# One block for a whole vision tower with routed experts: embedding, tower, tiles and last sum without phases between them

## The chip, the cores and the metric

The kernel runs on one core of a Trainium2 chip. The metric is the device time of one execution in microseconds (us). The times shown are those of three runs and of one profiled execution. TensorE (PE) multiplies matrices, and loads its weights beside it (PEld); VectorE (DVE), ScalarE (ACT) and GpSimd (POOL) work on rows in SBUF; SyncE (SP), ScalarE and GpSimd also issue DMAs. Each engine takes its instructions strictly in the written order and waits on semaphores.

## The reference

64 images of 3 x 96 x 96 become 64 x 37 tokens of 256 numbers: 36 patches each (768 numbers, layer norm, a 768 x 256 product, layer norm, positions) and a class token. Two layers follow, each adding to its input:

```
h = tokens(x)
h = h + attention0(norm(h))     # 16 heads, rotary, causal
h = h + ffn0(norm(h))           # ternary weights, quantised inputs, depthwise convolution, silu
h = h + attention1(norm(h))     # 16 heads, relative bias
h = h + experts(norm(h))        # 16 experts, best 2 of each token: gelu(x W1 + b1) W2 + b2, weighted; plus norm(h)
```

`experts` takes a softmax over 16 logits per token, keeps the two largest, scales them to sum to 1, and sums the two experts' outputs with these weights. The output is 64 x 37 x 256 numbers in float32, 2.42 MB.

## The kernel before

The program is three calls of `phase` (line 121). Each makes its semaphores, runs its blocks (a block ends with all engines waiting for each other), and clears the semaphores in a block of its own on GpSimd (line 131).

**`setup_embed`** (line 307) loads the constants and makes the tokens in six blocks of 384 patches, in two contexts of their own (three iterations). A block goes: load x (L514, SP), squares (L550, ACT), 36 products with the folded weights (L577, TensorE), the first half of the squares added to the second (`pair`, L609, GpSimd), 18 products for their sums (L584), then a chain between VectorE and GpSimd: variance (L647 to L655), power (L614), scale (L662), statistics (L667 to L675), power, normalise (L681, L685), positions (L623, GpSimd). SP then stores the block in some 13 pieces (L534) into `tokens_d`. VectorE rounds the ternary weights of the feed-forward part in four pieces (L455 to L462) between the blocks. Each context has one buffer for x, so the next load waits for the context's products.

**`tower`** (line 708) takes 16 groups of 8 images in two streams, a and b, four passes each: `project0`, `attend0`, `ffn`, `project1`, `attend1`. On each engine the steps of a and b, and of a routing stream c, are put in one order by a string of letters (`ORDER`, line 85; `interleave`, line 113). A pass begins with the load of h (L802), statistics (L839), and a power on GpSimd (L1089 to L1096), the normalising on ACT (L1155), transposes on TensorE (L1270) and four projections (L1277). At its end come the logits (L1464, L1004) and the stores of base and of the normalised rows (L808, L810). The routing (`route_vector`, line 210) works on batches of columns: batch 0 is the first three passes, batch 1 stream a's last group. It finds the two experts of each token and their places, and GpSimd scatters one tag per token and choice, one DMA per column and choice (L302: 36 + 6).

**`experts`** (line 1487) begins with batch 2, stream b's last group: VectorE from L233 on, then six scatters. VectorE works out which tile of 128 pairs belongs to which expert (L1692 to L1715), GpSimd gathers the tags of 52 tiles (L1564), and the tile loop runs: gather 128 rows (L1557), transpose (L1608), first layer (L1617), gelu (L1655), second layer (L1630), bias (L1751), weight (L1663), scatter to `weighted_d` (L1575). SP loads the experts' weights from the start of the phase, 512 KB at a time (L1544, L1547); they lie where the tower's tensors lay. In a second block of this phase the last stage runs: per group of 8 images two loads from `weighted_d` (L1774, SP and ACT) on 99 partitions with three rows of 1 KB each, two additions to `base` (L1789), and two stores (L1801, L1804). It loads into the space of the experts' first weights.

Of the kernel before, what the change touches and what calls it, by code (L numbers as in the profile page):

```python
# [22 lines left out]
F32 = mybir.dt.float32  # L23
BF16 = mybir.dt.bfloat16
# [27 lines left out]
J = 3  # L52
# [5 lines left out]
EITERS = EBLOCKS // CTX  # L58
POSITIONS = 3
# [18 lines left out]
BR = 3 * T  # L78


class Bag:
# [5 lines left out]
        "abbbabbbbaaabaabaababbbaaabbbaaabbaabbaababbbabaaababbbabbabbabaabbaabababaabbabbbaaaaaabaaaabbb"  # L87
        "aaabbbaabbaabbaaaabaabbbabbaaabaaaaaabbbbbbbbbaaabbbaaabbbaabbaabbbaaaababbbabaaabaabababbaaabba"
        "babaabbabaaabbbbbbabbbbaaabbbaaabbaabbaabbbbabbaaaababbabbbbbbbaaaaaaaaabbbaaabbbaaabbaabbaababb"
        "babaaababbabaabaabaabaaababababbaabaaabbbbbbababbbaabbbaaabbaabbaababbbabaaababacbbababbbbaaaaba"  # L90
        "ababbbaaabbbaaabbaacbbaabcaccbbbabaaababbbabbaabaabaabbcabbabaaabaababaaacbbccbaaaabaaacbbbaabbb"
        "aabbabbaaababbbaccbccccccccb"),
    "gpsimd": (
        "ababbbbaabaababaabaaabaababababbbbababbbbabaabbbbabaaaaabaababbabaaabbabaabbbabaaccbccccbcccaccc"
        "cccccccccccccccccccccacaccbbcccccc"),
    "scalar": (
        "ababbabbabaabababbabaabbbaaabbbaaabbaabababbbbaabbaabbbbaabaabaaaabbbbababbaaaaaabaababbaaabbbaa"
        "abbaababbaaabaaabaabbbbbbbaabbaaabbbaaabbbaaabbbbabaababaaaabbaabaabbbaaabbabbbbaaaabaabbabbbbba"
        "babbaabbbaaabbbabbaabaabbbabbbababaabaaaabaabbbaaabbbaaabbbaaabbaabababbbaabaabaabaabbaaaabbbbaa"
        "aaababaabbbbbbbbbaaabbbaaabbbaaabbaababbabaabaabbcabbaababababbaabbbaaabbbaaabbaabababbbbaabbaab"  # L100
        "abaaabbbabaaaaaaaababaabbbbabbaaaaabbbaaabbbaabbbabbaabcbb"),
    "tensor": (
        "abaabbbbbbaaabbaaabababbabababbaaabbbaababbabaababbabaababbabaababaabbbbabaabbabaabaaabbbabbaaba"
        "abbbbabaaaaaababaabbaaabbbaaabbabaababbabaaababaaabababbbbabaabaaaabaabbaabbbbbbabbababaabbabaab"
        "bbaaabbabaababbabababbbababaaabababbaaaaabbbbbababaabbaaaababbabbaaaababbbbbbababbabbabaaabbbaab"
        "abbabaababbbababbbababaaaababbabbbbabbabbabaaaaaaaabababbaababbaaabbbaababbabaababbabaababbabaab"
        "abaabbbbbaaaaababbaabaaaabaabbababaaaababbbbbabbabbabbbaaabbbaababbabaababbabaababbabaababaabbab"
        "aabbbabaabaabbabaabaabbbbaababbaaabbbaababbabaababbabaababbabaababaabbbbbaaababaaaabbabababaabac"
        "abaaaaabababababaaabbbaabbabbbaaaabbabaababbabaababbababbbbababbcb"),
# [36 lines left out]
def build(nc, d, out):  # L146
    h0 = nc.dram_tensor("tokens_d", (B * T + P, D), F32, kind="Internal").ap()
    base_d = nc.dram_tensor("base_d", (COLS, R, D), F32, kind="Internal").ap()
    xn_d = nc.dram_tensor("xn_d", (XROWS + P, D), F32, kind="Internal").ap()
    tags_d = nc.dram_tensor("tags_d", (TAGS, TAG), F32, kind="Internal").ap()  # L150
    weighted_d = nc.dram_tensor("weighted_d", (2 * XROWS + BUCKETS * P, D), F32, kind="Internal").ap()
    with ExitStack() as ctx:
# [8 lines left out]
        most = max(n for lo, n in BATCHES)  # L161
        r.pr, r.pr2, r.ta, r.tb = (sb("route_" + n, [R, most, E]) for n in ("probs", "rest", "a", "b"))
        r.oh = [sb(f"choice{n}", [R, most, E]) for n in range(2)]
        r.both = sb("both", [R, most, E], BF16)
        r.red, r.m1, r.m2, r.top = (sb("route_" + n, [R, most]) for n in ("red", "m1", "m2", "top"))
# [5 lines left out]
        k.logits = sb("logits", [R, COLS, E])  # L171
        k.ps = ctx.enter_context(nc.psum_tensor("ps", [P, 8, 512], F32))
        with ExitStack() as tower_ctx:
            def sbt(name, shape, dt=F32):
                return tower_ctx.enter_context(nc.sbuf_tensor(name, shape, dt))
            k.half = sbt("half", [P, J])
            k.attn = []
            for l in range(2):
                a = Bag()
                a.w = sbt(f"attn_w{l}", [P, 4, 2, D])  # L180
                a.qb, a.kb, a.vb = (sbt(f"attn_{n}b{l}", [P, 2]) for n in "qkv")
                a.ob = sbt(f"attn_ob{l}", [P, D])
                a.bias = sbt(f"score_bias{l}", [BR, 2, HT // 2], BF16)
                a.vbm = sbt(f"attn_vbm{l}", [P, 2, GH])
                k.attn.append(a)
            k.rot = sbt("rot", [P, P])
            k.cos, k.sin = sbt("cos", [P, T]), sbt("sin", [P, T])
            k.head_mask = sbt("head_mask", [P, QH])
            k.value_mask = sbt("value_mask", [GK, H])
            k.feat_mask = sbt("feat_mask", [P, 2, GH])  # L190
            k.ident3 = sbt("ident3", [BR, PR], BF16)
            k.eps3, k.minus3 = sbt("eps3", [P, J]), sbt("minus3", [P, J])
            k.w1 = sbt("w1", [P, 2, FH], BF16)
# [113 lines left out]
def setup_embed(nc, ctx, sem, d, k, h0, xn_d, tags_d, weighted_d):  # L307
# [201 lines left out]
    with nc.Block() as block:  # L509
        @block.sync  # L510
        def _(sp):
# [6 lines left out]
            for c in cs:  # L518
                load(c, 0)
# [1400 lines left out]
```

## Time and profile before

| | us |
|---|---|
| median of three runs | 1114.75 (1112.47 to 1116.2) |
| the profiled execution | 1111.69 |
| its span, first to last instruction | 1109.3 |
| TensorE, VectorE, ScalarE, GpSimd busy | 814.1, 689.0, 453.0, 306.1 |

The profile is of one execution. Its times in the views count from the span's first instruction. In a timeline a line is one instruction or several alike merged: start, length, engine, line, operation, what it writes and reads, and in brackets how long the engine had been idle and what ended that. In a table of stretches each engine has its busy time and its number of instructions; then the granted TensorE clock as a share of full speed, the mean busy share of the 16 DMA engines, and what they moved.

### The profile page before, as it was taken

To read this page: it belongs to the slowest core of one execution; us is meant where nothing else is said; L and a number is where in the kernel's file an instruction comes from. 1 tells how busy PE (TensorE), PEld (TensorE's weight loads), DVE (VectorE), ACT (ScalarE), POOL (GpSimd) and SP (SyncE) were. 2 spreads that over 40 slices of the span, in tenths; PEclk is the share of its full clock that TensorE was granted. 3 is DMA by queue.
4 is the path that set the end of the run, shared out by engine and by line. 5 is a ranking of instruction groups with operands and counts; after the bars stand their busy time and mean duration, and the time that the engine had idled before them with its cause. 6 is when DMAs were issued, how large, how long until landed. Compare 5 with 4: busy or idle time off the path is not lost. (4 is left out here: it accounts for less than half of the span.)

```text
span 1109.3 us, 18384 instructions
## 1 busy us (share of the span) xinstructions
PE 814.1 (73%) x6591; PEld 671.1 (60%) x6591; DVE 689.0 (62%) x1526; ACT 453.0 (41%) x1030; POOL 306.1 (28%) x374
## 2 busy tenths in 40 slices
PE   7576487379997379997379889448941899999940
PEld 6565266267766267766267767346731798999930
DVE  2678286978495977496877468886745333333315
ACT  1211244735544736554636544444420343444410
POOL 1344221020331010331010240106752454555410
PEclk9688599679999669999669889758965899999975
DMA  8641100000010000020000010000017894222217
GB/s 284 191 133 29 37 23 2 0 1 2 23 45 1 1 1 1 2 66 2 1 1 2 12 34 1 1 1 1 3 44 233 284 291 154 73 72 73 71 37 252
DMA packets 54774, 68.88 MB, mean 62 GB/s; under 512 B 9571, under 2 KB 46595, under 8 KB 54415
## 3 DMA queue, kind: packets, MB, share of 16 engines
q1 hardware_dynamic: 37468, 46.10, 13.0%
q0 software_dynamic: 6576, 13.79, 4.1%
q10 hardware_dynamic: 10642, 7.83, 2.3%
q8 instruction: 55, 0.90, 0.3%
q14 instruction: 33, 0.26, 0.1%
HBM read 50.69 MB, written 17.36 MB: 61 GB/s over the span
## 5 line engine op out<-in xcount | busy, mean ns | idle before, releaser
L1089 POOL TENSOR_TENSOR t_var<-t_mv,eps 99x3 f32<-99x3 f32 x32 | 6.2, 193 | 512.3 <-DVE t_mv L847 511.9
L1277 PE MATMUL ps<-t_xt,attn_w 128*128 128x296 f32 x384 | 109.7, 437 | 3.1 <-DVE t_region L855 3.1
L1617 PE MATMUL ps<-mxt,mw 128*128 128x128 f32 x832 | 103.1, 278 | 0.0
L1617 PEld LDWEIGHTS ps<-mxt,mw 128*128 128x128 f32 x832 | 98.8, 195 | 0.1
L1630 PE MATMUL ps<-ew,mht 128*128 x416 | 98.3, 380 | 0.7 <-ACT mht L1655 0.7
L1277 PEld LDWEIGHTS ps<-t_xt,attn_w 128*128 128x128 f32 x384 | 75.4, 202 | 30.5 <-issue 5.3
L1630 PEld LDWEIGHTS ps<-ew,mht 128*128 128x128 f32 x416 | 75.1, 190 | 9.0 <-issue 0.8
L1357 PEld LDWEIGHTS ps<-t_v,t_pt 111*64 111x64 f32 (+1 forms) x1536 | 71.2, 125 | 11.7 <-issue 6.1
L1357 PE MATMUL ps<-t_v,t_pt 111*64 111x51 f32 (+3 forms) x1536 | 76.9, 214 | 0.5
L1575 POOL DMA_INDIRECT weighted_d<-mo,to_rows x52 | 51.7, 995 | 91.3 <-ACT mo L1663 91.3
L1655 ACT ACTIVATE mht<-ps,tile_b 128x128 f32<-128x128 f32 x208 | 59.2, 368 | 43.0 <-PE ps L1617 43.0
L1190 ACT ACTIVATE t_pt<-ps 111x404 f32<-111x404 f32 (+1 forms) x128 | 47.0, 421 | 68.1 <-PE ps L1345 68.1
L1737 DVE COPY mw<-ew 128x1024 f32 x52 | 36.1, 694 | 55.3 <-issue 46.2
L1155 ACT ACTIVATE t_xh<-t_h,t_shift,t_rstd 99x256 f32<-99x256 f32 x72 | 38.0, 590 | 78.8 <-POOL t_shift L1096 78.8
L1751 DVE TENSOR_TENSOR mob<-ps,eb_all 128x256 f32<-128x256 f32 x52 | 22.1, 425 | 73.1 <-PE ps L1630 73.1
L885 DVE TENSOR_REDUCE t_mx<-ps 101x16 f32<-101x592 f32 x64 | 49.3, 770 | 19.7 <-PE ps L1332 19.4
L577 PE MATMUL ps<-wc,x 128*128 128x257 f32 x216 | 52.6, 405 | 11.2 <-DMA x<-in_x 11.2
L1345 PE MATMUL ps<-ident,t_sc 101*111 101x101 f32 x384 | 51.9, 272 | 10.3 <-DVE t_v L875 8.4
L1184 ACT ACTIVATE t_sc<-t_sc 101x592 f32<-101x592 f32 x64 | 43.7, 693 | 34.1 <-DVE t_sc L887 34.0
L1178 ACT ACTIVATE t_region<-ps,attn_vbm,feat_mask 128x296 f32<-128x296 f32 x96 | 49.2, 605 | 18.5 <-PE ps L1277 18.5
L1557 POOL DMA_INDIRECT mx<-xn_d,x_rows x52 | 50.5, 970 | 21.4 <-issue 15.2
L302 POOL DMA_INDIRECT tags_d<-tags,dest x48 | 47.9, 998 | 30.2 <-DVE dest L268 17.0
(218 smaller groups left out, 1762.3 us busy)
## 6 DMA issues: line engine op xcount, KB each, us to landing
ew<-in_W SPq DMA_DIRECT2D x32, 512.0 KB, 4.7
x<-in_x SPq DMA_DIRECT2D x6, 1152.0 KB, 8.3
t_h_in<-tokens_d SPq DMA_DIRECT2D x8, 297.0 KB
base_d<-t_qf SPq DMA_DIRECT2D x8, 297.0 KB
xn_d<-t_xh SPq DMA_DIRECT2D x8, 297.0 KB
base<-base_d SPq DMA_DIRECT2D x1, 2376.0 KB
ew<-weighted_d SPq DMA_DIRECT2D x8, 297.0 KB
ew<-weighted_d ACTq DMA_DIRECT2D x8, 297.0 KB
```

What stands on the lines that cost most here:

```text
L302: g.indirect_dma_start(tags_d, bass.IndirectOffsetOnAxis(ap=r.dest[i][:, col:col + 1], axis=0), r.tags[:, col, i, :], None).then_inc(sig[" ...
L577: t.matmul(ps[0:P, 4 * c.s + j, 0:D + 1], c.x[:, i, P * j:P * j + P], wc[:, i, :], start=(i == 0), stop=(i == KF - 1))
L885: v.tensor_reduce(mx, scores, AX.X, ALU.max).then_inc(c.sem["row_max"], 1)
L1178: vr = a.activation(c.vr[:, f, :, r, :], c.ps[:, 2 + f, 0:NT].rearrange(images, i=NI), ACT.Identity, bias=k.attn[l].vbm[:, f, r:r + 1], sc ...
L1277: mm = t.matmul(c.ps[:, bank, 0:NT], w[:, which, i, P * f:P * f + P], c.xt[:, i, 0:NT], start=(i == 0), stop=(i == 1))
L1345: tr = t.transpose(c.ps[0:GK, 2 + g // 4, PR * (g % 4):PR * (g % 4 + 1)], c.sc2[0:PR, q % 2, group_col(g):group_col(g) + GK], k.ident[0:PR ...
L1357: mm = t.matmul(c.ps[64 * i:64 * i + m, 3, Y0 + DV * h:Y0 + DV * (h + n)], c.pt[:, g, 64 * i:64 * i + m], c.v[:, 2 * (q % NPAIR) + i, h:h ...
L1557: g.indirect_dma_start(xb[i % XB][:, :], None, xn_d, bass.IndirectOffsetOnAxis(ap=x_rows[:, i:i + 1], axis=0)).then_inc(x_in[i % XB], 16)
L1575: g.indirect_dma_start(weighted_d, bass.IndirectOffsetOnAxis(ap=to_rows[:, i:i + 1], axis=0), c.o[:, :], None).then_inc(c.o_out, 16)
L1617: mm = t.matmul(c.ps[:, 1, P * m:P * m + P], c.w1[:, f, P * m:P * m + P], c.xt[:, f, :], start=(f == 0), stop=(f == 1))
L1630: mm = t.matmul(c.ps[:, 3, 0:D], c.ht[:, f, :], ew2[:, bass.ds(e, 1), f, :].rearrange("p o n -> p (o n)"), start=(f == 0), stop=(f == EH / ...
L1655: h = a.activation(c.ht[:, m, :], c.ps[:, 1, P * m:P * m + P], ACT.Gelu, bias=tile_b1[:, m, i:i + 1])
```

## The change

The three phases become one, `whole`, with one block at its end. The three functions no longer run blocks; they return programs of one engine each, and each engine runs the embedding and the tower in one interleaved order and then the experts' program:

```diff
+    with nc.Block() as block:
+        @block.sync
+        def _(sp):
+            first.sync(sp, second.load)
+            second.sync(sp)
+            third_part(third.sync, sp)
+        @block.vector
+        def _(v):
+            interleave("vector", [*second.vector(v), first.vector(v)])
+            third_part(third.vector, v)
...
-        next(streams["abc".index(which)], None)
+        next(streams["abcd".index(which)], None)
```

*The embedding is stream d.* All four strings of `ORDER` are new. They begin with 31 d on VectorE (of 35; the other four stand among the first eight letters after them, `adddadab`), 26 on GpSimd (all), 7 on ACT (all) and 27 on TensorE (all). The 32nd step of VectorE is stream a's first statistics; it stands between the sixth block's variance and its scaling. TensorE goes on with `aaaaaaababbbbbbbb`, GpSimd with `abbabbb`; before, TensorE began with `abaabbbbbb`. The six blocks use three buffers for x in turn, and the third load is issued behind the middle constants:

```diff
+    sp.dma_start(patches[block % XBUFS][:, :, :], d.x[:, EB * block:EB * (block + 1)]
...
+            if it == EITERS - 1:
+                sp.wait_ge(filled, 16 * 4)
+                sp.wait_ge(split_out, 16 * 3)
+                sp.wait_ge(setup_done, 2)
+                sp.wait_ge(gpsimd_set, ZERO_SET)
+                sp.wait_ge(b.prod_mm, 2)
+                sp.wait_ge(a.stored, 16 * stores(a, EITERS - 1))
+                tower_load(sp, 0)
...
+        for c in cs:
+            sp.wait_ge(c.stored, 16 * stores(c, EITERS))
+        sp.wait_ge(wq_step, WQ_STEPS)
+        tower_load(sp, 1)
```

So stream a's first load is issued before SP waits for the fifth block's tokens (the fourth's stores are issued by then), and stream b's after all stores and all ternary pieces. TensorE waits, ahead of each stream's first transposes, for the last read of that context's banks, and ahead of the first feed-forward products for the ternary weights. The rounded ternary weights overwrite the raw ones; the set of ones and zeros that the tower did first (L832 to L835) becomes a step of each stream. Three small tables are loaded with the late constants on ACT's queue, one small fill of `weighted_d` goes.

*Batch 2 is routed in the tower's streams.* `routing` runs three batches, not two, at the end of the orders (11 more c on VectorE, 6 on GpSimd, one each on ACT and TensorE). The large tables of batch 0 and the small ones of batches 1 and 2 are now separate.

*The tiles and the last stage follow without a block's end.*

```diff
+    def sync_program(sp):
+        for c in tower.cs:
+            tower.wait(sp, c, ITERS - 1, "logit", 1)
+        sp.wait_ge(sig["dests"], 2)
+        sp.dma_start(b1_rows[:, :], d.b1).then_inc(t_loaded.sem, 16)
         for e in range(E):
...
+        for c in cs:
+            sp.wait_ge(*past(c.o_out, 16 * (TILES // 2)))
+        for b in range(PIECES):
+            load_weighted(sp, b, 0)
```

ACT waits for the same two counters and loads the other half. Most of the experts' semaphores are the tower's, counted on from where it left them (`Past`). The tile loop itself is the same.

*The last stage has another shape.* `base_d`, the first part of `weighted_d` and the output are seen as 128 partitions of 8 pieces of 592 numbers; the tags hold the token's place in that order. Each piece is two loads, two additions and one store. The tower stores base in two DMAs (rows of 99 partitions twice, then of 98), not one:

```diff
+PIECES = 8
+PIECE = B * T * D // P // PIECES
...
+    in_pieces = lambda rows: rows.rearrange("r n -> (r n)").rearrange("(p b n) -> p b n", p=P, b=PIECES)
+    weighted_pieces = [in_pieces(weighted_d[B * T * n:B * T * (n + 1), :]) for n in range(2)]
+    out_pieces = in_pieces(out.rearrange("b t n -> (b t) n"))
```

## Rows read from the trace of the kernel before

**Rows 1.** Stretches between and within the stages: length, engines, clock, DMA share, GB/s.

```profile
102.00:127.00 25.00, 0.00 (x0) 0.00 (x0) 14.48 (x56) 0.58 (x2) 6.71 (x10) 0.55 0.20 57
127.00:822.00 695.00, 537.47 (x4866) 421.01 (x4866) 508.95 (x1108) 346.59 (x722) 150.40 (x216) 0.85 0.04 10
822.00:865.00 43.00, 4.73 (x24) 3.66 (x25) 15.07 (x62) 0.24 (x1) 17.06 (x18) 0.50 0.60 192
865.00:1067.00 202.00, 197.44 (x1350) 181.97 (x1349) 74.47 (x154) 86.86 (x261) 96.46 (x99) 0.99 0.43 135
```

**Rows 2.** Timeline from the embedding's end into the tower.

```profile
74.93 42.85 SPq L534 DMA_DIRECT2D tokens_d<-tok  x53
...
110.78 1.97 POOL L623 TENSOR_TENSOR tok<-z,pos 128x768 f32<-128x768 f32 x1 [2.17 <-DVE z L685]
...
119.92 0.76 SPq L802 DMA_DIRECT2D t_h_in<-tokens_d  x2
...
125.08 1.08 DVE L839 BATCH_NORM_STATS2 t_st<-t_h_in 99x6 f32<-99x256 f32 x3 [0.34 <-DMA t_h_in<-tokens_d]
...
127.07 1.57 PE L1270 MATMUL ps<-ident,t_xh 99*128 99x99 f32 x6 [25.23 <-ACT t_xh L1155]
...
128.89 1.58 PE L1270 MATMUL ps<-ident,t_xh 99*128 99x99 f32 x6 [0.25 <-ACT t_xh L1155]
...
130.43 4.80 PE L1277 MATMUL ps<-t_xt,attn_w 128*128 128x296 f32 x9
...
133.55 5.45 PE L1277 MATMUL ps<-t_xt,attn_w 128*128 128x296 f32 x18
```

**Rows 3.** Timeline within the embedding, third to sixth block.

```profile
49.96 9.69 PE L577 MATMUL ps<-wc,x 128*128 128x257 f32 x36 [5.82 <-DMA x<-in_x]
...
68.61 2.61 POOL L609 TENSOR_TENSOR xx<-xx 128x1152 f32<-128x1152 f32 x1
68.68 3.34 DVE L681 TENSOR_SCALAR z<-z,e_mv,e_rstd 128x256 f32<-128x256 f32 x3 [0.96 <-POOL e_rstd L614]
...
78.83 10.60 PE L577 MATMUL ps<-wc,x 128*128 128x257 f32 x36 [5.38 <-DMA x<-in_x]
...
80.25 1.06 DVE L681 TENSOR_SCALAR z<-z,e_mv,e_rstd 128x256 f32<-128x256 f32 x3 [0.96 <-POOL e_rstd L614]
...
84.76 1.99 POOL L623 TENSOR_TENSOR tok<-z,pos 128x768 f32<-128x768 f32 x1
...
91.38 0.16 DVE L647 TENSOR_SCALAR e_mean<-ps 128x3 f32<-128x3 f32 x1 [0.36 <-PE ps L584]
...
101.88 0.16 DVE L647 TENSOR_SCALAR e_mean<-ps 128x3 f32<-128x3 f32 x1 [0.47 <-PE ps L584]
```

**Rows 4.** Timeline from the last logits to the gather of tags.

```profile
821.59 0.21 DVE L1004 TENSOR_TENSOR logits<-ps,br 99x48 f32<-99x48 f32 x1 [0.32 <-PE ps L1464]
...
827.55 0.98 POOL L302 DMA_INDIRECT tags_d<-tags,dest  x1 [0.30 <-issue]
...
834.57 0.20 DVE L233 TENSOR_REDUCE route_m<-logits 99x3 f32<-99x48 f32 x1 [12.77 <-PEq L131]
...
841.27 0.98 POOL L302 DMA_INDIRECT tags_d<-tags,dest  x1 [12.74 <-DVE dest L268]
...
851.73 0.96 POOL L1564 DMA_INDIRECT base<-tags_d,bucket_of  x1 [3.03 <-DMA tags_d<-tags,dest]
```

**Rows 5.** Timeline after the last tile, and landing times of its tile's DMAs.

```profile
1066.58 0.97 POOL L1575 DMA_INDIRECT weighted_d<-mo,to_rows  x1 [0.76 <-ACT mo L1663]
1078.58 8.97 SPq L1774 DMA_DIRECT2D ew<-weighted_d  x8
...
DMA to landing us min/median/max: 2.4/2.4/3.4
```

**Rows 6.** Stretches of dense DMA: the first x loads, and the last stage.

```profile
8.00:12.00 4.00, 4.00 (x10) 3.19 (x11) 0.00 (x0) 1.76 (x5) 0.00 (x0) 1.00 1.07 409
1079.00:1108.00 29.00, 0.00 (x0) 0.00 (x0) 15.24 (x16) 0.00 (x0) 0.00 (x0) 0.50 0.73 251
```

More of the change, by code:

```diff
@@ L160, in build @@
         r = k.route = Bag()
[L161 to L165, printed above, removed]
+        r.space = [None] + [route_space(sb, "small", max(n for lo, n in BATCHES[1:]))] * (len(BATCHES) - 1)
         r.dest = [sb(f"dest{n}", [R, COLS], U32) for n in range(2)]
@@ new lines, with __init__, past, third_part @@
+class Past:
+    def __init__(self, sem, count):
+        self.sem, self.count = sem, count
+def past(signal, n):
+    return signal.sem, signal.count + n
+def third_part(program, engine):
+    program(engine)
+def route_space(sb, size, most):
+    r = Bag()
+    r.pr, r.pr2, r.ta, r.tb = (sb(f"{size}_route_{n}", [R, most, E]) for n in ("probs", "rest", "a", "b"))
+    r.oh = [sb(f"{size}_choice{n}", [R, most, E]) for n in range(2)]
+    r.both = sb(f"{size}_both", [R, most, E], BF16)
+    r.red, r.m1, r.m2, r.top = (sb(f"{size}_route_{n}", [R, most]) for n in ("red", "m1", "m2", "top"))
+    return r
@@ L210, in route_vector @@
 def route_vector(v, k, sig, batch, lo, n, logits_ready, count):
-    r = k.route
+    r, mine = k.route, k.route.space[batch]
     big = [R, n, E]
@@ L282, in route_tensor @@
     ranks, totals = bank[0:R, 0:n * E], bank[0:R, n * E:(n + 1) * E]
-    both = r.both[:, 0:n, :].rearrange("p c e -> p (c e)")
+    both = r.space[batch].both[:, 0:n, :].rearrange("p c e -> p (c e)")
     t.wait_ge(sig["chosen"], batch + 1)
@@ L1074, in second, with third @@
                 wait(v, a_, last, "logit", 1)
-            yield from route_vector(v, k, sig, 0, *BATCHES[0], first, count)
-            yield
-            yield from route_vector(v, k, sig, 1, *BATCHES[1], second, count)
-        interleave("vector", [*(steps(c, stage) for c in cs), routing()])
+            def third(v):
+                wait(v, b_, last, "logit", 1)
+            for batch, ready in enumerate((first, second, third)):
+                yield from route_vector(v, k, sig, batch, *BATCHES[batch], ready, count)
+                yield
+        return [*(steps(c, stage) for c in cs), routing()]
     def gpsimd_program(g):
@@ L1140, in routing @@
         def routing():
-            for batch in range(2):
+            for batch in range(3):
                 yield from route_gpsimd(g, k, sig, batch, *BATCHES[batch], tags_d)
-        interleave("gpsimd", [*(steps(c, stage) for c in cs), routing()])
-        g.wait_ge(sig["scattered"], 16 * 2 * (BATCHES[0][1] + BATCHES[1][1]))
+        return [*(steps(c, stage) for c in cs), routing()]
     def scalar_program(a):
@@ L1255, in routing @@
         def routing():
-            for batch in range(2):
+            for batch in range(3):
                 yield
                 route_scalar(a, k, sig, batch, BATCHES[batch][1])
-        interleave("scalar", [*(steps(c, stage) for c in cs), routing()])
+        return [*(steps(c, stage) for c in cs), routing()]
     def tensor_program(t):
```

1152 lines of the change are left out of this document (603 added, 549 removed).

## The prediction

> **What bounds the kernel now.** I read the stretches first: the stages and the gaps between them, with the busy time of each engine. The tower (127 to 822 us) takes 695 us, of which TensorE is busy 537 and VectorE 509; the tiles (865 to 1067) hold TensorE 197 of 202 us at granted clock 0.99 [rows 1]. Neither is touched inside. Between them TensorE does nothing for 25 us at 102 to 127, and 4.7 us of work in 43 at 822 to 865 [rows 1]; a third hole opens after the last tile. So nothing busy bounds the joints, and the timeline there says what does. At the first, the embedding's last addition of positions starts at 110.78 and takes 1.97, SP then has token stores to issue until 117.78, the block ends, both h_in loads start at 119.92, and TensorE's first transposes follow at 127.07 (stream a) and 128.89 (stream b) [rows 2]. At the second, the last logits are there at 821.59 + 0.21, yet the last routing batch begins at 834.57: VectorE sat idle 12.77 us, and it is a phase end that ended it [rows 4]. At the third, the last scatter is issued at 1066.58 and lands 2.4 us later, while the last stage's loads start at 1078.58 [rows 5].
>
> **Joint 2, the routing batch in the tower's streams.** The same operations run, 12.8 us earlier on VectorE: by the code its chain goes from the logits through 32 small steps to the places. What is late next is GpSimd: its queue holds the six scatters of batch 1 first, the last starting at 827.55, at one per 1.29 (0.98 and the 0.30 in front) [rows 4]. So batch 2's first scatter can start at 827.55 + 1.29 = 828.8. Its places need 841.27 - 834.57 = 6.7 us from the start of the batch [rows 4]: 821.8 + 6.7 = 828.5, which is covered. Gain 841.27 - 828.8 = 12.4. Everything behind (the other scatters, the gather of tags at 851.73, tiles) follows in the same order. The weights move up with it: SP now waits for the stores of the tower, for both logits and for batch 0's places, all past by about 823, before 512 KB loads start. They shared the DMA engines with the scatters before too. Bounds: 10 if landings slow down beside the loads, 13 if GpSimd's queue were free. I take 12.4.
>
> **Joint 3, the last stage without a phase.** SP and ACT wait for the two scatter counters themselves. The last scatter has landed by 1066.58 + 0.97 + 2.4 = 1070.0; two semaphore waits later the loads go. 1078.58 - 1070.0 = 8.6 [rows 5]; I take 8.5, with 6.5 to 9 as bounds (the landing is a median, the worst is 3.4). If the second queue's counter is late, ACT's half of the loads is late with it.
>
> **The last stage's own size.** Before, its DMAs have 99 partitions with rows of 1 KB; after, 128 partitions with rows of 2368 B (592 numbers), and one store per piece, not two. The bytes stay: in the stretch 1079 to 1108, 251 GB/s for 29 us is 7.28 MB, at a DMA share of 0.73. When 128-partition loads fill the engines, share and rate are 1.07 and 409 GB/s [rows 6]. At full share with the rate per share unchanged, 29 becomes 29 x 0.73 = 21.2 us, a gain of 7.8; at 409 GB/s it would be 17.8, a gain of 11; if memory and not the engines sets the 251 GB/s, it is 0. VectorE's 16 additions get shorter and lie beside the transfers. Nearest to the first, less a start that does not shrink, I take 7 (0 to 11).
>
> The Trainium skill ("DMA: Bandwidth & Descriptors", section on why a DMA increments its semaphore by 16) says that a DMA uses the largest number of engines up to 16 that divides its slowest dimension: 11 for 99 partitions, 16 for 128. By that rule the stage would shrink by 5/16, an estimate of 9.1, and the sum would be 2 us lower.
>
> **Joint 1, the embedding as a fourth stream.** Three parts.
>
> First the embedding itself. A third x buffer takes away TensorE's two waits for loads, 5.82 and 5.38 [rows 3]. But VectorE is right behind: before the variance of the fifth and sixth block it idled 0.36 and 0.47 only [rows 3]. It works block by block in order, so these 11.2 us are not the gain. Some of its time is stretched by GpSimd's pair addition running beside it (the same three operations took 3.34 at 68.68 beside the addition that starts at 68.61, and 1.06 at 80.25 without one) [rows 3], and the new order puts that addition elsewhere. Bounds 0 and 11; I take 5. Against it: the third x load goes ahead of SP's small fills, and three more small loads stand in ACT's queue ahead of its second squares, some 1 us.
>
> Then stream b. Its load waits, as before, for all token stores and all ternary weights, since its space overlies the embedding's. The phase end goes (117.78 to 119.92, of which a landing stays: 1.5 gained). With the 5 that is 6.5, so b's transposes come at 122.4 in place of 128.89.
>
> Then stream a, whose space is free earlier. Its load is issued after the fourth block's stores: positions done by 86.75 [rows 3], 13 issues of 42.85/53 = 0.8 us at most [rows 2], so by about 97, and VectorE reaches a's statistics, written between the sixth block's variance and its projection, at 101.88 - 5 = 97. That is the wait the change adds: behind it in VectorE's queue stand the sixth block, its stores and b's load, so each us that a's load is late costs b one. It is not late by much. But GpSimd's order has all 26 embedding steps ahead of a's first power; the last addition ends at 112.75 - 5 = 107.8, so a's transposes come at about 110, 17 us earlier than 127.07. TensorE then has seven steps of a before b's first. In the old order two of a's projections stood ahead of b's; those 8 matmuls at 4.80/9 = 0.53 us [rows 2] are 4 us more that b no longer waits for. So the tower's end moves by 6.5 (b alone), by 6.5 + 4 = 10.5 (b with its way free) or by 17 (a's lead kept whole). Bounds 6 and 17; I take 12, as the stages that follow use both streams.
>
> Rows show the clock low after a hole: it is granted at 0.55 and 0.50 of full speed in the two holes (2.4 GHz is full, 1.2 the lower level), and nine matmuls took 4.80 us just after one against 18 in 5.45 a little later [rows 1, 2]. The Trainium skill ("TensorE: Matmul & The Clock Gate", part 1) says that the throttled clock is the default and that activity releases it, which speaks against a head start in small bursts. By that rule b's first steps could be cold again, the 4 us would be paid back, and the sum would be 4 higher.
>
> **Sum.** 12 + 12.4 + 8.5 + 7 = 39.9. The profiled execution took 1111.7 (span 1109.3 and 2.4 around it), so 1071.8. The median of the runs is 3.1 above that execution, which is partly scatter; I put the forecast at 1073.
>
> **Rivals.** *The head start is given back* (14%). Counted in the written orders, the mean lead of a over b in each pass stays within 0.6 steps of the old one, so after the first stage the streams run as before, and if b's start sets the tower and the embedding's VectorE chain does not shorten, joint 1 gives only the phase end, 1.5. Then 1111.7 - 1.5 - 27.9 = 1082, or 1084 as a median. For it: VectorE's idle time of 0.36 before the fifth block; against: TensorE's hole of 25 us. *The last stage is bound by memory* (12%): its 7 us are nil, 1080. For it: 409 GB/s was reads alone, here a third are writes; against: the share of 0.73 all through. *The embedding shrinks by all of its load waits and a's lead is kept* (8%): joint 1 gives 11 + 1.5 + 10 = 22, 1063. *Slower than before* (4%): the orders of every queue in the tower are new, and an instruction written too early holds its whole engine. Four passes share 695 us, 174 each; once the new order costs over 10 us in each pass (6%), the 40 are gone, and at 12 the time is 1121. For it: TensorE already idles 158 us in the tower; against: the old and the new order have the same lead and the same work. *No change* (2%): the joints' waits come back as waits for the same data; the logits at 821.8 speak against it.
>
> **Numbers.** The forecast's own case has 60%, 1066 to 1080. The range over the rivals and the bounds of the terms (smallest 6 + 10 + 6.5 + 0 = 22.5, largest 17 + 13 + 9 + 11 = 50) is 1058 to 1090. About 0.3% is what a measurement of this kernel can tell from no change. Faster by more: 0.94; within: 0.02; slower: 0.04.
>
> **What would show it.** TensorE's hole between embedding and tower under 12 us, with a's transposes some 10 us before b's; VectorE passing from the last logits to the last batch's maximum in under 1 us, with GpSimd's scatters in one row of 12; the last loads about 4 us after the last scatter's issue; a DMA share near 1 in the last stage, over in about 22 us. Wrong would be: a tower longer than 695 us by more than 8 from b's first transposes to b's logits, VectorE held at a's statistics, or the last stage still at 250 GB/s.

## The result, and the profile after

The changed kernel takes 1097.95 us (median; 1095.85 to 1100.96), the kernel before, run beside it, 1114.95. The ratio is 0.9839 with a 95% interval of 0.9814 to 0.9864: faster by about 17 us, not by the 40 forecast. 1098 lies outside the range of 1058 to 1090. The profiled execution took 1095.85, with a span of 1094.1.

The stretches of the profile after, in the columns of [rows 1], with the hole between embedding and tower cut in two:

```profile
102.00:115.00 13.00, 0.00 (x0) 0.00 (x0) 11.59 (x39) 0.50 (x1) 6.22 (x8) 0.50 0.16 41
115.00:128.00 13.00, 8.28 (x26) 5.54 (x26) 2.44 (x9) 4.43 (x10) 1.39 (x4) 0.76 0.15 44
128.00:829.00 701.00, 530.83 (x4840) 416.12 (x4840) 517.78 (x1115) 342.55 (x713) 148.95 (x213) 0.85 0.03 10
829.00:861.00 32.00, 4.90 (x26) 3.76 (x26) 15.70 (x64) 0.24 (x1) 18.11 (x18) 0.50 0.82 265
861.00:1069.00 208.00, 199.55 (x1350) 184.27 (x1348) 74.36 (x154) 87.03 (x261) 98.49 (x99) 0.97 0.41 131
```

Two stages that the prediction took as untouched have grown: the tower from 695 to 701 us, although a's first steps now lie ahead of the stretch, and the tile loop from 202 to 208. The whole, stretch by stretch, from the two traces:

| stretch | before | after | gain | forecast |
|---|---|---|---|---|
| start to b's first transposes | 128.9 | 128.1 | 0.8 | with the next row: 12 |
| to b's last logits | 692.7 | 701.1 | -8.4 | |
| to the tiles' first layer | 43.7 | 32.0 | 11.7 | 12.4 |
| tile loop, to the last scatter's issue | 201.3 | 207.6 | -6.3 | 0 |
| to the last stage's loads | 12.0 | 2.5 | 9.5 | 8.5 |
| last stage | 30.7 | 22.8 | 7.9 | 7 |
| sum | 1109.3 | 1094.1 | 15.2 | 39.9 |

**The joints behind the tower** went as forecast. The timeline that answers [rows 4]:

```profile
829.17 0.21 DVE L1129 TENSOR_TENSOR logits<-ps,br 99x48 f32<-99x48 f32 x1 [0.32 <-PE ps L1598]
829.41 0.20 DVE L295 TENSOR_REDUCE small_route_m<-logits 99x3 f32<-99x48 f32 x1
...
836.63 0.98 POOL L365 DMA_INDIRECT tags_d<-tags,dest  x1 [0.30 <-DVE dest L330]
```

VectorE passes from the logits to the last batch without idling, and the batch's first scatter comes 7.5 us after the logits, not 19.7. At the last joint, where [rows 5] showed 12.0 us from the scatter to the loads, there are 2.5:

```profile
1068.81 0.97 POOL L1727 DMA_INDIRECT weighted_d<-mo,to_rows  x1 [0.75 <-ACT mo L1808]
1071.29 4.42 SPq L1682 DMA_DIRECT2D ew<-weighted_d  x8
```

The last stage's stretches (the last two columns are the DMA share and GB/s, 0.73 and 251 in [rows 6]):

```profile
1075.00:1080.00 5.00, 0.00 (x0) 0.00 (x0) 4.26 (x6) 0.00 (x0) 0.00 (x0) 0.50 1.04 410
1080.00:1085.00 5.00, 0.00 (x0) 0.00 (x0) 4.90 (x8) 0.00 (x0) 0.00 (x0) 0.50 1.02 367
1085.00:1090.00 5.00, 0.00 (x0) 0.00 (x0) 2.85 (x4) 0.00 (x0) 0.00 (x0) 0.50 1.03 401
```

The share is full and the rate is that of the first x loads, with stores among the loads: memory did not set the 251 GB/s.

**From the embedding into the tower** (answers [rows 2]):

```profile
112.46 0.20 POOL L1220 TENSOR_TENSOR t_var<-t_mv,eps 99x3 f32<-99x3 f32 x1
...
115.24 1.48 PE L1402 MATMUL ps<-ident,t_xh 99*128 99x99 f32 x6 [21.75 <-ACT t_xh L1285]
...
117.48 5.80 PE L1409 MATMUL ps<-t_xt,attn_w 128*128 128x296 f32 x16 [0.76 <-ACT t_xt L1290]
118.74 0.30 SPq L925 DMA_DIRECT2D t_h_in<-tokens_d  x1
...
123.82 0.47 DVE L980 TENSOR_TENSOR t_region<-ps,sin 128x296 f32<-128x296 f32 x1 [8.61 <-PE ps L1426]
124.21 1.07 DVE L964 BATCH_NORM_STATS2 t_st<-t_h_in 99x6 f32<-99x256 f32 x3
...
128.09 1.49 PE L1402 MATMUL ps<-ident,t_xh 99*128 99x99 f32 x6 [3.81 <-ACT t_xh L1285]
...
130.40 2.27 PE L1409 MATMUL ps<-t_xt,attn_w 128*128 128x296 f32 x4
```

Stream a starts 11.8 us earlier than before, b only 0.8, and TensorE's hole ahead of a is still 21.75 us (25.23 before). b's load is issued at 118.74 (119.92 before), and VectorE has b's statistics written behind a's first rotation, for which it sits idle 8.61 us. The embedding itself has not shrunk: the addition of positions of the last block starts at 110.65, at 110.78 before.

**Within the embedding** (answers [rows 3]):

```profile
37.73 5.07 ACT L635 ACTIVATE xx<-x 128x384 f32<-128x384 f32 x12 [24.26 <-issue]
...
47.17 0.16 DVE L758 TENSOR_SCALAR e_mean<-ps 128x3 f32<-128x3 f32 x1 [6.83 <-PE ps L677]
...
73.29 1.81 POOL L723 TENSOR_TENSOR tok<-z,pos 128x768 f32<-128x768 f32 x1 [2.17 <-DVE z L797]
73.32 1.80 DVE L760 SCALAR_TENSOR_TENSOR e_mean<-e_mean 128x3 f32<-128x3 f32 x1
75.06 2.62 POOL L705 TENSOR_TENSOR xx<-xx 128x1152 f32<-128x1152 f32 x1
...
75.35 2.35 DVE L766 TENSOR_SCALAR e_var<-e_var 128x3 f32<-128x3 f32 x1
...
100.89 0.15 DVE L758 TENSOR_SCALAR e_mean<-ps 128x3 f32<-128x3 f32 x1
```

TensorE's waits for x are down to one of 0.63 us, and from 65 us on VectorE no longer waits for TensorE: each block's variance follows the step before at once. But ScalarE issues its late loads for longer ahead of the second block's squares (24.26 us, 21.02 before). VectorE idles 6.83 us there, where it idled 2.37 before, and reaches that variance 3.0 us later than before (44.17). And its small steps beside GpSimd's additions last until those end: 73.32 + 1.80 = 75.12 and 73.29 + 1.81 = 75.10; 75.35 + 2.35 = 77.70 and 75.06 + 2.62 = 77.68. Alone they take 0.16 and 0.17.

### The profile page after: what moved, and what is told of

Read it like the earlier page. It is cut to its first block, busy times and chain, and to the rows that moved or that the text cites. A ratio compares the mean times of both kernels' runs of the same rounds, so it can differ in the third digit from the quotient of the medians.

```text
span 1094.1 us, 18335 instructions
## 1 busy us (share of the span) xinstructions
PE 818.6 (75%) x6591; PEld 674.9 (62%) x6591; DVE 695.3 (64%) x1526; ACT 453.3 (41%) x1030; POOL 308.8 (28%) x374
## 4 chain that ended last, share of the span: by engine, by line
PE 43%; DVE 27%; POOL 8%; issue 7%; ACT 7%; DMA 5%; ACTq 2%; SPq 0%; DVEq 0%; POOLq 0%
PE ps L1765 8%; PE ps L1778 7%; PE ps L1409 6%; PE ps L1489 5%; POOL tags_d L365 4%; PE ps L1506 3%; PE ps L1477 3%; DVE t_v L1000 3%; DMA mx<-xn_d,x_rows 2%; ACTq L640 2%; DVE t_mx L1010 2%; PE ps L1464 2%; PE ps L1402 2%; DVE t_region L1068 2%; ACT t_xh L1285 2%
## 5 line engine op out<-in xcount | busy, mean ns | idle before, releaser
L1409 PE MATMUL ps<-t_xt,attn_w 128*128 128x296 f32 x384 | 112.5, 447 | 8.8 <-DVE t_region L980 7.1
L1727 POOL DMA_INDIRECT weighted_d<-mo,to_rows x52 | 54.0, 1039 | 95.7 <-ACT mo L1808 93.4
L1489 PEld LDWEIGHTS ps<-t_v,t_pt 111*64 111x64 f32 (+1 forms) x1536 | 71.2, 125 | 11.7 <-issue 6.1
L993 DVE TENSOR_SCALAR t_region<-t_region,head_mask 128x592 f32<-128x592 f32 x64 | 42.1, 723 | 26.6 <-ACT t_region L1299 26.5
L1709 POOL DMA_INDIRECT mx<-xn_d,x_rows x52 | 50.1, 964 | 20.3 <-issue 15.2
L1808 ACT ACTIVATE mo<-mob,pair_weight 128x256 f32<-128x256 f32 x52 | 26.4, 508 | 68.3 <-DVE mob L1899 68.3
## 6 DMA issues: line engine op xcount, KB each, us to landing
base<-base_d SPq DMA_DIRECT2D x1, 2368.0 KB, 11.7
```

Source lines behind the costliest of these rows:

```text
L1409: mm = t.matmul(c.ps[:, bank, 0:NT], w[:, which, i, P * f:P * f + P], c.xt[:, i, 0:NT], start=(i == 0), stop=(i == 1))
L1489: mm = t.matmul(c.ps[64 * i:64 * i + m, 3, Y0 + DV * h:Y0 + DV * (h + n)], c.pt[:, g, 64 * i:64 * i + m], c.v[:, 2 * (q % NPAIR) + i, h:h ...
L1709: g.indirect_dma_start(xb[i % XB][:, :], None, xn_d, bass.IndirectOffsetOnAxis(ap=x_rows[:, i:i + 1], axis=0)).then_inc(x_in[i % XB].sem, 16)
L1727: g.indirect_dma_start(weighted_d, bass.IndirectOffsetOnAxis(ap=to_rows[:, i:i + 1], axis=0), c.o[:, :], None).then_inc(c.o_out.sem, 16)
```

## The experiments

Each is told by its median and by its ratio to the kernel before with a 95% interval; the changed kernel's is 0.9839 (0.9814 to 0.9864). Lines of the timeline are those of each kernel. Gains against the changed kernel are differences of medians, each of four to six runs that lie 1 to 9 us apart: a single gain of 6 us is mostly, not always, clear of that scatter, and the intervals of three of them (base in pieces, GpSimd's order, the early squares) overlap the changed kernel's by 0.001 to 0.002.

### The tile loop and the tower

**The load of base in pieces.**

```diff
-        sp.dma_start(base[:, :, :], in_pieces(base_d)).then_inc(base_in.sem, 16)
+        for b in range(PIECES):
+            sp.wait_ge(*past(cs[0].x_turned, 8 + 2 * b))
+            sp.dma_start(base[:, b, :], in_pieces(base_d)[:, b, :]).then_inc(base_in.sem, 16)
```

> The changed kernel, but the load of base (2.42 MB, issued in one piece at 908.24) is cut into its 8 pieces and each waits for two tiles more, from tile 14 on. Theory: that one load holds the gathers of the next tiles (TensorE waited 7.4 us for them in the tile loop against 3.0 before, and was cold for 10 us behind the longest wait), so the loop shrinks from 207.6 us to 202 to 204 (201.3 before), TensorE's wait for gathers falls to 4 or less, and the whole takes 4 to 6 us less than the changed kernel's 1098. Rival: the expert weights, which are loaded up to 908, hold the gathers; then the loop stays within 1 us of 207.6 and the time within 1 of 1098.

Measured: 1091.93 us, 0.9782 (0.9742 to 0.9822), 6.0 us less. In the changed kernel's timeline a gather issued just ahead of base's load keeps TensorE waiting until 917.30, and the first layer behind the wait runs at the lower clock (3.62 us for 16 products that took 1.95 at 909.14; the granted clock over 911 to 921 is 0.75, with base in pieces 1.00):

```profile
908.17 0.96 POOL L1709 DMA_INDIRECT mx<-xn_d,x_rows  x1 [0.30 <-issue]
908.24 0.52 SPq L1699 DMA_DIRECT2D base<-base_d  x1
...
917.30 0.69 PE L1756 MATMUL ps<-ident,mx 128*128 128x128 f32 x2 [4.49 <-DMA mx<-xn_d,x_rows]
917.78 3.62 PE L1765 MATMUL ps<-mxt,mw 128*128 128x128 f32 x16
```

TensorE's transposes over the tile loop (idle time before them stands last), of the kernel before, of the changed kernel, and with base in pieces:

```profile
L1608 PE MATMUL ps<-ident,mx 128*128 128x128 f32 x102 | 20.3, 282 | 3.0 <-DMA mx<-xn_d,x_rows 3.0
```

```profile
L1756 PE MATMUL ps<-ident,mx 128*128 128x128 f32 x102 | 20.4, 282 | 7.4 <-DMA mx<-xn_d,x_rows 7.4
```

```profile
L1758 PE MATMUL ps<-ident,mx 128*128 128x128 f32 x102 | 20.4, 282 | 1.3 <-DMA mx<-xn_d,x_rows 1.1
```

The theory holds, by more than it gave: the loop, from its first layer to the last scatter, falls from 207.6 to 199.6 us, below the 201.3 of before. The whole shows 6 of these 8; in kernels with the same tower steps the tower takes 701.0 to 704.3 us in the profiled execution, here the latter. The kernel before also loads base in one piece, issued at 911.68, but on 99 partitions in rows of 1 KB, and there the wait is the small one of the first line. So it is the one load in the new layout; which trait of the layout holds the gather was not tried.

**The old order of the tower's steps.** The ORDER strings of all four engines follow the kernel before from the second half of the first of the four passes on. (The expectations call a pass a round and count three; there are four.)

> The changed kernel, but from the second half of the first of the three rounds of the tower on, its four engines take the steps of streams a and b in the written order of the kernel before (embedding, start and last routing batch stay as changed). Theory: the tower lost its 8 us (701.1 us from b's first transposes to b's logits, 692.7 before) by the new order at the two joints between the rounds, 4 us each at 300 to 315 and at 470 to 490; with the old order it takes 693 to 695, and the whole 6 to 8 us less than 1098. Rival: the order is not it (the second store of base per round, the a stream's early start, or the routing's place do it); then the tower stays above 699 and the time within 2 us of 1098.

Measured: 1091.31 us, 0.9776 (0.9745 to 0.9808), 6.6 us less; the tower takes 697.7 us from b's first transposes to b's logits. So the order is a cause, though in that execution 5 us of the 8.4 were still there, and 2.2 us of the gain lie in the tile loop (205.4 us), which the edit does not touch.

**Which engine's order.** GpSimd's string alone, and the other three alone:

```diff
-        "ddddddddddddddddddddddddddabbabbbaabaababbaaaababbaaaabbabbbababbbababbbabbaaaaabaabbababaabaaababbabbbaa
...
+        "ddddddddddddddddddddddddddabbabbbaabaababbaaaaabaababababbbbababbbbabaabbbbabaaaaabaababbabaaabbabaabbbab
...
```

> The changed kernel with the old order of streams a and b on GpSimd alone (from the first round's second half on); VectorE, ScalarE and TensorE keep the new one. Theory: at the joints between the rounds GpSimd's new order puts both streams' final additions (1.81 us each, only SP's stores wait for them) ahead of the rotation's cosine products, which VectorE's sums and then TensorE's projections wait for; the first product comes 2.9 us later there and VectorE's steps lie beside more of GpSimd's work (6.83 us for four copies of the keys that take 1.84 alone). With the old order on GpSimd alone the tower takes 694 to 697 us and the time is 1091 to 1094. Rival: VectorE's and TensorE's order is it: 1097 to 1099 here.

> The complement: VectorE, ScalarE and TensorE with the old order from the first round's second half on, GpSimd with the new one. By the theory on GpSimd the loss stays: tower 699 to 703 us, time 1096 to 1099, and if the two orders now disagree, more. By the rival the loss goes: 1091 to 1093.

Measured: 1092.84 us, 0.9799 (0.9765 to 0.9833), with GpSimd's old order alone; 1098.02 us, 0.9831 (0.9795 to 0.9867), with the other three. The two towers took 697.5 and 703.3 us. Over all eight kernels that have the new order on GpSimd the tower took 701.0 to 704.3 us, over all eight that have the old one there 694.3 to 698.8. So it is GpSimd's order, 5 to 6 us of it. The timeline of the changed kernel at the joint between the first two passes:

```profile
297.99 1.81 POOL L1238 TENSOR_TENSOR t_qf<-t_h,t_xh 99x768 f32<-99x768 f32 x1
...
301.27 1.82 POOL L1238 TENSOR_TENSOR t_qf<-t_h,t_xh 99x768 f32<-99x768 f32 x1
303.06 3.13 POOL L1244 TENSOR_TENSOR t_region<-t_region,cos 128x296 f32<-128x296 f32 x4
...
304.18 0.47 DVE L980 TENSOR_TENSOR t_region<-ps,sin 128x296 f32<-128x296 f32 x1 [0.82 <-PE ps L1426]
304.57 1.95 DVE L987 TENSOR_TENSOR t_qt<-t_region 128x296 f32<-128x296 f32 x2
...
307.89 6.83 DVE L993 TENSOR_SCALAR t_region<-t_region,head_mask 128x592 f32<-128x592 f32 x4
```

and with the old order on GpSimd:

```profile
298.00 0.76 POOL L1224 TENSOR_TENSOR t_region<-t_region,cos 128x296 f32<-128x296 f32 x1
...
303.07 1.81 POOL L1218 TENSOR_TENSOR t_qf<-t_h,t_xh 99x768 f32<-99x768 f32 x1
...
305.65 0.83 DVE L967 TENSOR_TENSOR t_qt<-t_region 128x296 f32<-128x296 f32 x2
...
307.27 5.36 DVE L973 TENSOR_SCALAR t_region<-t_region,head_mask 128x592 f32<-128x592 f32 x4
```

In the new order both final additions, whose result only SP's stores wait for, stand ahead of the cosine products, whose first starts 5 us later (303.06 and 298.00). The products then lie beside VectorE's sums and its four copies of the keys: 6.83 us, and 5.36 with the old order, where a later group of the same copies takes 1.84. At the next joint the new order again puts an addition first; the changed kernel, then the kernel before:

```profile
469.25 1.82 POOL L1238 TENSOR_TENSOR t_qf<-t_h,t_xh 99x768 f32<-99x768 f32 x1
...
472.55 2.21 POOL L1244 TENSOR_TENSOR t_region<-t_region,cos 128x296 f32<-128x296 f32 x3
```

```profile
469.57 2.93 POOL L1113 TENSOR_TENSOR t_region<-t_region,cos 128x296 f32<-128x296 f32 x4
472.45 1.82 POOL L1107 TENSOR_TENSOR t_qf<-t_h,t_xh 99x768 f32<-99x768 f32 x1
```

From b's products for the logits to TensorE's last products with `score_bias`, the three joints take 36.7, 37.1 and 46.2 us in the changed kernel, and 33.6, 33.3 and 45.1 in the kernel before, which is 3, 4 and 1 us less. With the old order on GpSimd they take 35.5, 33.2 and 47.7: the second is won back whole, the first by 1 us, the third not at all. That it is the place of the additions is read off these lines; they were not moved by themselves. With the old order 2 to 6 us of the 8.4 stay (towers of 694.3 to 698.8 us). Which wait makes them up was not found; part may be scatter, as the trace of the kernel before is of an execution 3 us below its median.

### The embedding

**The second block's squares first.**

```diff
         square(cs[0], 0)
+        square(cs[1], 0)
         for dst, src in late_loads:
             a.dma_start(dst, src).then_inc(late_loaded, 16)
         yield
-        square(cs[1], 0)
...
         pair(a, 0, True)
+        pair(b, 0, True)
         g.wait_ge(start_step, POS_DONE)
```

> The changed kernel, but ScalarE squares the second block of patches ahead of issuing its 33 late loads, and GpSimd adds that block's pairs right behind the first block's. Theory: VectorE's chain through the six blocks sets the embedding's end and b's start sets the tower's; VectorE's idle 6.83 us before the second block's variance goes, every later block moves up by 5 to 6, b's first transposes come at 122 to 124 (128.09), and the whole takes 4 to 6 us less than 1098. Rival: the later blocks wait for their x loads or for GpSimd instead, so VectorE idles later for the same time: b's transposes at 127 or later, time within 2 of 1098. Second rival: b starts earlier and the tower gives it back: its logits still at 829.

Measured: 1091.96 us, 0.9794 (0.9755 to 0.9833), 6.0 us less. VectorE's idle 6.83 is gone (the second variance at 39.73), the sixth block ends 3.6 us earlier, b's first transposes come at 124.33, and b's logits at 825.33, also 3.8 earlier; nothing is given back in the tower. The other 2 lie in the tile loop (206.2 us against 207.6) and just ahead of it, which the edit does not touch.

**Two buffers for x** (`XBUFS = 2`).

> The changed kernel with two buffers for x in place of three. Theory: the third buffer is worth nothing to the end, as VectorE and not TensorE paces the embedding: b's first transposes within 2 us of 128.09, time within 2 us of 1098, and perhaps 1 or 2 less, as the third x load no longer competes with ScalarE's late loads (second squares back from 37.7 to about 34). Rival, the prediction's own term: the buffer is worth 5 us, so without it b's transposes come at 131 to 134 and the time is 1101 to 1104.

Measured: 1109.83 us, 0.9937 (0.9906 to 0.9968): 12 us slower than with three, more than the rival gave. Both were wrong, since neither looked at GpSimd's order:

```profile
51.83 2.63 POOL L705 TENSOR_TENSOR xx<-xx 128x1152 f32<-128x1152 f32 x1 [9.31 <-ACT xx L635]
54.42 0.85 POOL L710 TENSOR_TENSOR e_rstd<-e_var,half 128x3 f32<-128x3 f32 x1
...
55.30 1.27 DVE L773 SCALAR_TENSOR_TENSOR z<-ps,e_rstd,out_bias 128x256 f32<-128x256 f32 x3 [10.58 <-POOL e_rstd L710]
```

The change writes the third block's pair addition ahead of the second block's power. With two buffers that addition waits for the squares of an x that comes late, and VectorE idles 10.58 us behind it. The kernel before had two buffers and the power first. So the third buffer is worth 12 us to the new order; what the new order costs by itself was not run. Together they leave the embedding's end where it was (110.65 and 110.78).

**No pair additions.** TensorE sums all six squares, GpSimd adds none:

```diff
-            g.tensor_tensor(c.xx[:, 0:KF // 2, :], c.xx[:, 0:KF // 2, :], c.xx[:, KF // 2:KF, :], ALU.add)
...
-                for i in range(KF // 2):
+                for i in range(KF):
```

> The changed kernel, but GpSimd no longer adds the two halves of the squares (six additions of 2.6 us); TensorE sums all six instead of three (nine column products more per block, about 0.11 us each). Theory: VectorE paces the embedding and its own small steps are stretched where they lie beside these additions (2.88 us for 0.46 at 57.57, 2.35 for 0.17 at 75.35, 3.07 for 0.76 at 87.07: 6.9 us in all), and the second block's sum of squares waits 2.6 us for one: b's first transposes come 7 to 9.5 us earlier, at 118.5 to 121, and the time is 7 to 10 us less than 1098. Rival: the stretches have another cause (the position additions, DMA) and stay: only the 2.6 us go.

Measured: 1097.42 us, 0.9828 (0.9800 to 0.9856), no difference that can be told. The stretched steps are short again (the cast at 57.13 takes 0.46), but now TensorE is late with its sums, and VectorE waits for them:

```profile
74.88 0.16 DVE L756 TENSOR_SCALAR e_mean<-ps 128x3 f32<-128x3 f32 x1 [4.54 <-PE ps L677]
...
100.36 0.16 DVE L756 TENSOR_SCALAR e_mean<-ps 128x3 f32<-128x3 f32 x1 [3.76 <-PE ps L677]
```

The additions do stretch VectorE's steps, as the theory says, but the last addition of positions comes only 2.2 us earlier (108.49) and b's transposes 1.2 (126.91): TensorE, which has the sums to do instead, is the next to be late. What the stretch costs by itself this edit does not show.

### The head start

**Without it.** a's first load is issued with b's, and VectorE has all embedding steps first:

```diff
-                tower_load(sp, 0)
...
         sp.wait_ge(wq_step, WQ_STEPS)
+        tower_load(sp, 0)
         tower_load(sp, 1)
```

> The changed kernel without stream a's head start: its first load is issued just ahead of b's, behind all token stores and all ternary weights, and VectorE has all embedding steps ahead of a's statistics. Theory: the head start is given back within the first round, as b's start sets it (a's transposes were 11.8 us earlier than before and the first attention 2.0): a's transposes come at 122 to 124, b's at 128 to 130, and the time is within 3 us of 1098. Rival, the prediction's own term: a's lead is worth 4 us by two projections out of b's way, or 10 with its lead kept: 1102 to 1108.

Measured: 1105.97 us, 0.9909 (0.9888 to 0.9930), 8 us slower, as the rival says, but not for its reason:

```profile
118.17 0.76 SPq L905 DMA_DIRECT2D t_h_in<-tokens_d  x2
...
125.56 1.48 PE L1382 MATMUL ps<-ident,t_xh 99*128 99x99 f32 x6 [32.59 <-ACT t_xh L1265]
...
135.44 0.47 DVE L960 TENSOR_TENSOR t_region<-ps,sin 128x296 f32<-128x296 f32 x1 [11.68 <-PE ps L1406]
...
139.71 1.49 PE L1382 MATMUL ps<-ident,t_xh 99*128 99x99 f32 x6 [3.81 <-ACT t_xh L1265]
```

Both loads are issued together, yet b starts 14 us behind a, since VectorE's new order has b's statistics behind a's first rotation. The order that comes with the head start needs it. So the old order was run without it:

> The changed kernel without stream a's head start and with the tower's steps in the written order of the kernel before from its first instruction on (each engine has all embedding steps first, then the old order of a and b; a's and b's first loads are issued together behind all token stores). To be read beside the kernel with the old order and the head start, 1091.3. Theory: the run without head start but with the new order (1106.0) was slow because TensorE's new order puts seven of a's steps ahead of b's first (b's transposes 14 us behind a's), which pays only when a is early; the head start itself is worth little: a's and b's transposes at 124 to 127 as in the kernel before less the phase end, time 1090 to 1094. Rival: the head start is worth the 8 us that the run without it lost: 1098 to 1101.

Measured: 1085.92 us (1081.82 to 1090.60), 0.9722 (0.9691 to 0.9754). Transposes of a and b at 125.52 and 127.54, tower 694.3 us: without any head start this is 5 us less than the old order with it. The four runs scatter widely. The same start with the two other edits, beside the three edits together:

> The changed kernel with all three edits that were each worth about 6 us: base's load spread over the tiles, the old order of streams a and b from the first round's second half on, the second block's squares ahead of the late loads. Theory: the three lie at three places one after the other on the path (embedding, tower, tiles), so they add: 1098 - 6.0 - 6.6 - 6.0 = 1079, 1077 to 1082. Rival: the tower takes its time from how the two streams happen to fall in step, so that an earlier start or another order is partly given back there: 1084 to 1088, with a tower of 700 us or more from b's first transposes to b's logits.

> The kernel without head start and with the old order throughout (1085.9), with base's load spread and the second block's squares early. Theory: the head start and the new order of the start cost about 5 us and the two edits add to what is left: 1085.9 - 6 - 6 = 1074, 1072 to 1076; the tower 692 to 695 us from b's first transposes to b's logits. Rival: the 1085.9 is mostly scatter of four runs (1081.8 to 1090.6) and the head start is worth nothing either way: 1078 to 1080, as the kernel with the three edits (1078.7).

Measured: 1078.73 us, 0.9666 (0.9647 to 0.9685), with the head start; 1078.43 us, 0.9667 (0.9637 to 0.9697), without. b's transposes at 123.76 and 124.70, the towers 695.2 and 694.5 us. Two things follow. The three edits add, 19.2 us of 18.6, so they are three places on one path. And stream a's head start of 12 us, with the order that goes with it, is worth nothing: b starts within 1 us of the same time and sets the rest.

**A longer head start.** a's first power stands two embedding steps earlier in GpSimd's order, alone and on top of the fastest kernel then:

```diff
-        "ddddddddddddddddddddddddddabb
...
+        "ddddddddddddddddddddddddaddbb
...
```

> The changed kernel with nothing but that edit (a's first power on GpSimd two embedding steps earlier). Theory: a's transposes at 107 to 108.5 (115.24), so the prediction's 110 fails only by GpSimd's order; VectorE's idle 8.61 us before a's first rotation goes, b's statistics start when b's load has landed (about 121.5) and no longer at 124.21, b's transposes at 125 to 126 (128.09), time 2 to 3 us less than 1098. Rival: b stays bound by TensorE's seven steps of a (cold at 0.53 us a product), its transposes at 128 and the time at 1098; second rival: the whole lead is kept: 1091.

> The fastest kernel so far (three edits, no pair additions, 1076.9) with stream a's first power on GpSimd two embedding steps earlier, ahead of the sixth block's second power and its addition of positions. Theory: a's statistics have been there for 8 us when GpSimd takes them, so a's transposes come 7 us earlier (101 to 102, from 108.25); VectorE then no longer holds b's statistics behind a's first rotation and b's transposes follow b's load, 2 to 3 us earlier: 1074 to 1075. Rival: the larger lead of a is kept, 1070; second rival: VectorE's step beside these small operations and the cold clock eat it: 1076 to 1078.

Measured: alone 1095.46 us, 0.9816 (0.9790 to 0.9842), a's transposes at 106.74 and b's at 125.60, as the theory says; the intervals overlap, so the gain of 2.5 is not certain. On top of the other edits 1079.44 us, 0.9671 (0.9647 to 0.9696), no gain on 1076.93: a's transposes at 103.31, b's at 122.27 (122.51 without it).

### The fastest kernels

> All three edits of the run before and the pair additions left to TensorE. Theory: the additions beside VectorE cost 7 us on the path whatever else is done there, so this takes 6 to 8 us less than the kernel with the three edits, about 1072. Rival: with the second block's squares early, b's start is set by SP's token stores (27 issues at 0.54 us) or by the x loads and no longer by VectorE: within 2 us of the kernel with the three edits.

> The kernel without head start, old order throughout, base's load spread, second block's squares early, and the pair additions left to TensorE. Theory: as in the two earlier comparisons (1098.0 and 1097.4, 1078.7 and 1076.9) the pair additions are worth 0 to 2 us, since TensorE's sums are late instead of VectorE's steps: within 2 us of the same kernel with the pairs. Rival: with b's load bound by the embedding's end alone, the shorter chain of VectorE counts in full: 5 to 7 us less.

Measured: 1076.93 us, 0.9644 (0.9625 to 0.9663), and 1076.71 us, 0.9638 (0.9607 to 0.9670). The pair additions are worth 0 to 2 us in all three comparisons, within what can be told apart. Both kernels are some 39 us faster than the kernel before, run beside them, and 21 faster than the change: nearly the time that was forecast for the change itself.

## Why the prediction was wrong, point by point

Between the two profiled executions 24.7 us of the forecast are missing. Joint 1 gave 0.8 us of 12, the tower's orders took 8.4, and the tile loop took 6.3; the other terms gave 1.2 more than forecast.

- **Joint 2 (12.4) held**: 12.2 at the batch's first scatter, 11.7 at the tiles' first layer. GpSimd's queue set it, as written: the scatters run in one row.
- **Joint 3 (8.5) and the last stage's size (7) held** with 9.5 and 7.9. Joint 3 lies above its bound of 9: the sum put 2.4 us to the landing behind the 0.97 of the issue, but the loads start 2.48 us after the issue began. The rival that memory bounds the last stage falls: 367 to 410 GB/s at a share above 1. The estimate from the Trainium skill ("DMA: Bandwidth & Descriptors", section on why a DMA increments its semaphore by 16) was 9.1, for 7.9 measured; the stage shrank to 0.74 of its length (22.8 of 30.7 us) where the rule has 11/16 = 0.69, so the trace agrees roughly.
- **Joint 1, the embedding itself (5): the term was 0.** [Rows 3] showed that VectorE idled 0.83 us in all ahead of the last two blocks; the 5 us rested on the stretch beside GpSimd going away. It did not: the same additions stand beside other steps, and where TensorE took them over, TensorE was late instead (74.88, 4.54 us). The written bound of "some 1 us" for the late loads was too small as well: the second block's variance came 3.0 us later than before, and moving the squares ahead of the loads brought b's transposes 3.8 us forward (6.0 in the median). The embedding behind it only made those 3 us good.
- **Joint 1, stream a (transposes at 110, the tower's end 12 earlier): a step and its worth were wrong.** a's transposes came at 115.24. VectorE was not held at a's statistics (they start at 103.17, right behind the step before), and GpSimd's place was read rightly, but the embedding did not shrink. What the lead is worth was the larger miss: the first rival, that it is given back and only the phase end stays (1.5), had the mechanism. b did not find its way free; VectorE's order held it behind a (128.09, and 125.60 with a's power earlier, where 122.4 was forecast). The row on the clock bears that out: a's 16 projections take 5.80 us (0.36 each, 0.30 in the 18 of [rows 2]), and b's first four 2.27 (0.57 each), slow again after TensorE had waited 3.81 for b (granted clock 0.56 over 127 to 131). That is what the rule quoted from the Trainium skill ("TensorE: Matmul & The Clock Gate", part 1) let expect, and the stretch of 115 to 128 has a granted clock of 0.76, a mix of the two levels.
- **The tower's orders (0): the step that failed for 8.4 us.** The prediction counted a's lead over b on each engine, found it within 0.6 steps of the old one, and took the tower as unchanged. The lead says nothing of which step of one engine stands beside which of another: GpSimd's new order, which has final additions ahead of cosine products, costs 5 to 6 us of it; what makes up the rest stays open. The mechanism stood among the rivals (an instruction written too early holds its engine), at 10 us a pass and 4%.
- **The tile loop ("neither is touched inside", 0): the step that failed for 6.3.** The new layout of base, priced as a gain in the last stage, also changed its one load (2368 KB), from 99 partitions in rows of 1 KB to 128 partitions, at the very time when the gathers run: TensorE waited 7.4 us for them, not 3.0. In pieces the load costs nothing.

## What to carry to other kernels

Where several engines follow written orders, compare the orders against each other and not engine by engine: ask for each step that moved who waits for its result, and put results that only a store waits for behind those that another engine waits for. A lead for one of two interleaved streams is worth only what the order lets the other stream use. And a change of layout is to be priced at every DMA that reads or writes it, each beside what runs at that time.

## What the runs showed of the hardware

A small VectorE step beside a GpSimd addition ends with that addition, to 0.02 us (75.12 and 75.10, 77.70 and 77.68), while a step that reads PSUM keeps its 0.47 us beside the cosine products (304.18). The Trainium skill ("SBUF — State Buffer", section "Who interferes with whom") says that GpSimd's ports are VectorE's second pair, that a VectorE step with two inputs in SBUF contends there with a GpSimd instruction that reads SBUF, and that a copy, cast or tensor_scalar in a mode with both ports is blocked for the whole instruction when GpSimd issued first. These rows, a step with two inputs in SBUF (73.32) and a tensor_scalar (75.35), agree with it.

A large load can slow a gather issued just ahead of it: the gather of 908.17, with the load at 908.24, kept TensorE waiting until 917.30, 9.1 us later, when the other gathers of the loop whose landing shows landed in 2.7 to 4.9 us. With base in pieces no gather of the loop did so (1.1 us of waits in all), and in the kernel before, whose load goes to 99 partitions, all of them together made TensorE wait 3.0 us.
